# A graph-attention and expert kernel: edges shifted by 64 slots, node state in one array, and a first stage in another order

### Which function is being tuned?

```python
x = x + gnn(_layernorm(x), edge_index)          # x: 1250 x 1024, 40000 edges, dst sorted ascending
x = x + ffn(_layernorm(x))                      # product keys, top 8 of 2048 experts, and a gated MLP

# gnn
x = x * jax.lax.rsqrt(mean(x * x) + EPS) * rms_w
x = x @ W_down                                  # 1024 -> 256
src = concatenate([src, arange(n)]); dst = concatenate([dst, arange(n)])
xl = (x @ Wl).reshape(n, 4, 64); xr = (x @ Wr).reshape(n, 4, 64)
msg = xl[src] + xr[dst]
e = einsum('ehd,hd->eh', where(msg > 0, msg, 0.2 * msg), att)
m = segment_max(e, dst); p = exp(e - m[dst])
alpha = p / (segment_sum(p, dst)[dst] + 1e-16)
out = segment_sum(alpha[..., None] * xl[src], dst)
return out @ W_up                               # 256 -> 1024
```

### Which lines change?

Host side, the edges are padded in front by 896 slots and not by 960. The node state (sums and maxima) is one array with both halves of the heads side by side, in SBUF and in DRAM, so it is saved by one transfer of rows of 1,056 bytes where four were used, two of them with pieces of 8 bytes, and read back by one transfer for each group where two were used. In the first stage VectorE's statistics and normalising of group 0 come ahead of the table, the statistics of the other groups are made one group at a time among the rest of the work, and the copies of z, xl and xr out of PSUM go from VectorE to ScalarE. TensorE begins to project when the table's results have been read from PSUM.

```diff
+        nodes = slot4[:, KH * D:].rearrange("p (t a s) -> p t a s", t=NT + 1, a=2)
+        acc_all = nodes[:, :, :, 0:HEADS // 2 * SLOT].rearrange("p t a (i s) -> p t a i s", s=SLOT)
+        m_all = nodes[:, :, :, HEADS // 2 * SLOT:ST]
...
-        state_dram = nc.dram_tensor("state_rows", (2, ROWS, ST), F32, kind="Internal").ap()
+        state_dram = nc.dram_tensor("state_rows", (ROWS, 2, ST), F32, kind="Internal").ap()
...
             def sp_front(at, after, then, far):
                 sp_edges(at)
-                for a in range(2):
-                    rows = state_dram[a, :, :].rearrange("(t p) s -> p t s", p=P)
-                    sp.dma_start(rows[:, :, 0:HH * SLOT], acc_all[:, :, a * HH:(a + 1) * HH, :].rearrange("p t h s -> p t (h s)")).then_inc(state_stored, 16)
-                    sp.dma_start(rows[:, :, HH * SLOT:ST], m_all[:, :, a * HH:(a + 1) * HH]).then_inc(state_stored, 16)
+                sp.dma_start(state_dram.rearrange("(t p) a s -> p t (a s)", p=P), nodes.rearrange("p t a s -> p t (a s)")).then_inc(state_stored, 16)
                 sp_edges(after)
...
             for g in range(NG):
-                for a in range(2):
-                    sp.dma_start(acc_all[:, 2 * g:2 * g + 2, a * HH:(a + 1) * HH, :].rearrange("p t h s -> p t (h s)"),
-                                 state_dram[a, 2 * g * P:(2 * g + 2) * P, 0:HH * SLOT].rearrange("(t p) n -> p t n", p=P)).then_inc(acc_back[g], 16)
+                sp.dma_start(nodes[:, 2 * g:2 * g + 2, :, :].rearrange("p t a s -> p t (a s)"),
+                             state_dram[2 * g * P:(2 * g + 2) * P, :, :].rearrange("(t p) a s -> p t (a s)", p=P)).then_inc(acc_back[g], 16)
...
+            def act_projected(g):
+                act.wait_ge(xlr_ps, g + 1)
+                t2 = slice(2 * g, 2 * g + 2)
+                act.activation(xl[:, t2, 0:HID], ps[:, 5:7, 0:HID], ACT.Copy).then_inc(xlr_ready, 1)
+                act.activation(xr[:, t2, :], ps[:, 5:7, HID:2 * HID], ACT.Copy).then_inc(xlr_ready, 1)
+
+            act_deviations(0)
+            act_turned_x(0)
+            act_deviations(1)
+            for g in range(NG):
+                act_z(g)
+                if g + 2 < NG:
+                    act_deviations(g + 2)
+                if g + 1 < NG:
+                    act_turned_x(g + 1)
+                act_projected(g)
...
             last.then_inc(wdn_scaled, 1)
-            dve_statistics(list(range(1, NG)))
+            dve.wait_ge(bnd_ps, 1)
+            kc = ck[0:NCH, :]
...
+            dve_statistics([1])
+            dve.wait_ge(bnd_ps, 4)
...
+            dve.sem_inc(bnd_ready, 1)
+            dve_normalised(1)
...
+            for g in range(NG):
+                if g + 2 < NG:
+                    dve_statistics([g + 2])
+                    dve_normalised(g + 2)
                 dve_linear_scores(g)
...
+            pe.wait_ge(bnd_ready, 5)
             pe.wait_ge(wdn_scaled, 1)
-            with pe.Fori(0, NG - 1) as g:
+            for g in range(NG):
                 pe_z(g)
-                pe_turn_x(g + 1)
+                if g + 1 < NG:
+                    pe_turn_x(g + 1)
                 pe_xlr(g)
-            pe_z(NG - 1)
-            pe_xlr(NG - 1)
...
-    front = -len(src) % 1024
+    front = -len(src) % 1024 // 128 * 128
```

More of the change, by code:

```diff
@@ L84, in gnn_then_peer_ffn @@
         xs = sb("xs", [P, NT, D])
-        slot4 = sb("slot4", [P, (NT + 1) * HEADS * SLOT + KH * D])
-        acc_all = slot4[:, KH * D:].rearrange("p (t h s) -> p t h s", t=NT + 1, h=HEADS)
+        slot4 = sb("slot4", [P, (NT + 1) * 2 * ST + KH * D])
+        nodes = slot4[:, KH * D:].rearrange("p (t a s) -> p t a s", t=NT + 1, a=2)
+        acc_all = nodes[:, :, :, 0:HEADS // 2 * SLOT].rearrange("p t a (i s) -> p t a i s", s=SLOT)
+        m_all = nodes[:, :, :, HEADS // 2 * SLOT:ST]
         wup_s = slot4[:, 0:KH * D].rearrange("p (k n) -> p k n", k=KH)
@@ L121, in gnn_then_peer_ffn @@
         att_b = carve(KH * HEADS).rearrange("p (k h) -> p k h", k=KH)
-        m_all = carve((NT + 1) * HEADS).rearrange("p (t h) -> p t h", t=NT + 1)
         visits = carve(2 * (MAXV + 1), I32).rearrange("p (a v) -> p a v", a=2)
@@ L286, in gnn_then_peer_ffn @@
         xl_ready = sem("xl_ready")
+        xlr_ready = sem("xlr_ready")
         attb_zero = sem("attb_zero")
@@ L487, in rows_at @@
             def rows_at(b):
-                return [state_dram[a, bass.ds(b, WN), :] for a in range(2)]
+                return [state_dram[bass.ds(b, WN), a, :] for a in range(2)]
             def load_state(b):
@@ L508, in sp_front @@
                 sp_edges(far)
-                sp.wait_ge(state_stored, 64)
+                sp.wait_ge(state_stored, 16)
             def sp_both(at, before, after, then, far):
@@ L514, in sp_both @@
                 store_state(before.v - 1, b_out)
-                sp.wait_ge(state_stored, 32 * before.v + 96)
+                sp.wait_ge(state_stored, 32 * before.v + 48)
                 sp.sem_inc(sp_turn, 1)
@@ L523, in sp_last @@
                 store_state(at.v - 1, b_out)
-                sp.wait_ge(state_stored, 32 * at.v + 96)
+                sp.wait_ge(state_stored, 32 * at.v + 48)
                 sp.sem_inc(sp_turn, 1)
@@ L527, in sp_last @@
                 store_state(at.v, b_in)
-                sp.wait_ge(state_stored, 32 * at.v + 128)
+                sp.wait_ge(state_stored, 32 * at.v + 80)
                 sp.sem_inc(sp_turn, 1)
@@ L632, in _, with act_deviations, act_turned_x, act_z @@
             act.sem_inc(xnt_ready, 1)
-            for n, t in enumerate((slice(0, 2), slice(2, NT))):
-                act.wait_ge(var_ready, 2 * n + 1)
+            def act_deviations(g):
+                t = slice(2 * g, 2 * g + 2)
+                act.wait_ge(var_ready, 2 * g + 1)
                 act.activation(nrm[:, 1, t], nrm[:, 0, t], ACT.Sqrt).then_inc(sd_ready, 1)
-                act.wait_ge(var_ready, 2 * n + 2)
+                act.wait_ge(var_ready, 2 * g + 2)
                 act.activation(nrm[:, 3, t], nrm[:, 2, t], ACT.Sqrt).then_inc(sd_ready, 1)
[L639 to L642, removed]
+            def act_turned_x(g):
                 act.wait_ge(xnt_ps, g + 1)
                 act.activation(xnt.rearrange("p k c -> p (k c)"), banks(0, 4), ACT.Copy).then_inc(xnt_ready, 1)
+            def act_z(g):
+                act.wait_ge(zt_ps, g + 1)
+                act.activation(zt.rearrange("p k c -> p (k c)"), banks(4), ACT.Copy).then_inc(zt_ready, 1)
+            def act_projected(g):
[13 more added lines that the diff above has]
+                act_projected(g)
             act.wait_ge(sz_ready, 1)
@@ L811, in _, with dve_statistics @@
             dve.sem_inc(bnd_ready, 1)
+            def dve_statistics(groups):
+                t0, t1 = 2 * groups[0], 2 * groups[-1] + 2
+                for g in groups:
+                    dve.wait_ge(x_in[g], 16)
+                    if g == NG - 1:
+                        dve.wait_ge(x_tail, 16)
+                    for t in (2 * g, 2 * g + 1):
+                        for a in range(2):
+                            dve.bn_stats(stats[:, t, a, :], xs[:, t, a * 512:a * 512 + 512])
+                dve.drain()
+                for t in range(t0, t1):
+                    dve.bn_aggr(meanvar[:, t, :], stats[:, t, :, :].rearrange("p a s -> p (a s)"))
+                dve.drain()
+                n = nrm[:, :, t0:t1]
+                dve.tensor_scalar(n[:, 0, :], meanvar[:, t0:t1, 1], 1e-5, None, ALU.add).then_inc(var_ready, 1)
+                dve.wait_ge(sd_ready, t0 + 1)
+                dve.reciprocal(n[:, 1, :], n[:, 1, :])
+                dve.drain()
+                dve.tensor_tensor(n[:, 2, :], n[:, 1, :], n[:, 1, :], ALU.mult)
+                dve.drain()
+                dve.tensor_tensor(n[:, 2, :], n[:, 2, :], meanvar[:, t0:t1, 1], ALU.mult)
+                dve.drain()
+                dve.tensor_scalar(n[:, 2, :], n[:, 2, :], 1e-6, None, ALU.add).then_inc(var_ready, 1)
+                dve.wait_ge(sd_ready, t0 + 2)
+                dve.reciprocal(n[:, 3, :], n[:, 3, :])
+                dve.drain()
+                dve.tensor_tensor(n[:, 3, :], n[:, 3, :], n[:, 1, :], ALU.mult)
+                dve.drain()
@@ new lines, in dve_normalised, with dve_linear_scores @@
+            def dve_normalised(g):
+                if g > 0:
+                    dve.wait_ge(xnt_ps, g)
+                for i in range(2):
+                    t = bass.ds(2 * g + i, 1)
+                    last = dve.tensor_scalar(xn[:, i, :], xs[:, t, :].rearrange("p o d -> p (o d)"),
+                                             meanvar[:, t, 0], nrm[:, 3, t], ALU.subtract, ALU.mult)
+                last.then_inc(xn_ready, 1)
+            def dve_linear_scores(g):
+                t2 = bass.ds(2 * g, 2)
+                dve.wait_ge(xlr_ready, 2 * g + 1)
+                dve.tensor_tensor(self_m, xl[:, t2, 0:HID], att_lin.rearrange("p (o n) -> p o n", o=1).broadcast_to((P, 2, HID)), ALU.mult)
```

(104 more changed lines are left out.)

### What does the profiler show before the change?

The page is one execution under the profiler, slowest core; times in us unless marked ns, Lnnn a source line. Parts: engine busy times, 40 slices in busy tenths (PEclk is TensorE's granted clock), DMA queues, the critical chain, the costliest instruction groups (busy, mean ns, idle before and its releaser), DMA issues.

```text
span 1676.1 us, 26752 instructions
## 1 busy us (share of the span) xinstructions
PE 1430.1 (85%) x8510; PEld 979.3 (58%) x8510; DVE 1124.8 (67%) x3331; ACT 393.0 (23%) x628; POOL 431.4 (26%) x421
## 2 busy tenths in 40 slices
PE   3953888787778787467999999979999999999997
PEld 1741555555545554334877877765767676767673
DVE  6762676767677675445477686867767686777773
ACT  0101454555455444212211121110100000000000
POOL 1004788888888887000000000000000000000000
PEclk9986889999999998778999999989999999999999
DMA  5027555555555558160100002331032121010121
GB/s 199 0 84 138 153 151 161 144 160 148 161 144 159 146 163 116 24 230 0 65 15 14 28 14 79 119 117 57 28 107 79 56 81 56 28 57 29 57 104 47
DMA packets 89310, 155.71 MB, mean 93 GB/s; under 512 B 28140, under 2 KB 55532, under 8 KB 89264
## 3 DMA queue, kind: packets, MB, share of 16 engines
q1 hardware_dynamic: 68144, 91.47, 17.0%
q0 software_dynamic: 21120, 63.66, 14.8%
HBM read 136.03 MB, written 19.05 MB: 93 GB/s over the span
## 4 chain that ended last, share of the span: by engine, by line
PE 51%; DVE 3%; PEld 1%; issue 1%; ACT 1%; DMA 0%; DVEq 0%; SPq 0%; PEldq 0%; ACTq 0%
PE ps L1589 16%; PE ps L1571 14%; PE ps L1532 12%; PE ps L1554 3%; PE ps L1499 3%; PE ps L1541 1%; PE ps L1580 1%; DVE arena L1261 1%; DVE arena L1269 1%; PEld ps L1571 1%; PE ps L1508 1%; PEld ps L1554 0%; ACT arena L720 0%; DVE xs L1127 0%; DVE xs L1287 0%
## 5 line engine op out<-in xcount | busy, mean ns | idle before, releaser
L1589 PE MATMUL ps<-slot,arena 128*128 128x512 f32 x480 | 212.3, 601 | 5.3 <-DVE arena L1281 2.9
L597 POOL DMA_INDIRECT slot<-xl_rows,arena x176 | 203.8, 1158 | 50.2 <-issue 48.6
L597 POOL DMA_INDIRECT arena<-xl_rows,arena x176 | 201.4, 1145 | 50.5 <-issue 48.6
L1571 PE MATMUL ps<-arena,slot 128*128 (+2 forms) x960 | 206.6, 376 | 2.9 <-ACT arena L771 2.9
L1571 PEld LDWEIGHTS ps<-arena,slot 128*128 128x128 f32 x960 | 182.5, 191 | 23.6 <-issue 3.7
L1261 DVE SCALAR_TENSOR_TENSOR arena<-arena 128x128 f32<-128x128 f32 x640 | 171.5, 346 | 12.6 <-DMA arena<-comp_rows 8.8
L1589 PEld LDWEIGHTS ps<-slot,arena 128*128 128x128 f32 x480 | 92.5, 193 | 116.1 <-issue 112.5
L1269 DVE SCALAR_TENSOR_TENSOR arena<-arena 128x128 f32<-128x128 f32 x480 | 136.8, 347 | 8.9
L1532 PE MATMUL ps<-arena,slot 128*128 (+2 forms) x640 | 136.7, 374 | 2.2 <-ACTq L377 2.2
L1532 PEld LDWEIGHTS ps<-arena,slot 128*128 128x128 f32 x640 | 121.5, 190 | 15.9 <-ACTq L377 2.6
L1287 DVE TENSOR_TENSOR xs<-xs,ps 128x2048 f32 (+1 forms) x20 | 45.8, 2288 | 126.2 <-PE ps L1589 125.8
(11 more groups left out here) (242 smaller groups left out, 2079.7 us busy)
## 6 DMA issues: line engine op xcount, KB each, us to landing
arena<-comp_rows SPq DMA_DIRECT2D x40, 576.5 KB, 3.7
arena<-in_dst SPq DMA_DIRECT2D x44, 512.0 KB
slot<-in_down_t POOLq DMA_DIRECT2D x3, 2048.0 KB, 8.7
slot<-in_up POOLq DMA_DIRECT2D x3, 2048.0 KB, 10.3
comp_rows<-arena SPq DMA_DIRECT2D x10, 576.5 KB, 3.0
xs<-in_x SPq DMA_DIRECT2D x4, 1024.0 KB, 10.4
out<-xs SPq DMA_DIRECT2D x4, 1024.0 KB
state_rows<-arena SPq DMA_DIRECT2D x90, 33.0 KB
```

What stands on the lines that cost most here:

```text
L597: pool.indirect_dma_start(gath[u][:, t, :], None, xl_dram[:, :], bass.IndirectOffsetOnAxis(ap=idx[u][:, t:t + 1], axis=0)).then_inc(g_in[u ...
L1571: last = pe.matmul(banks(6, 2)[:, j * GT:j * GT + n], dn_s[q][:, k, j * P:(j + 1) * P], hg[:, k, :], start=(k == 0), stop=(k == KD - 1))
L1589: last = pe.matmul(banks(2 + 2 * i + n), v_t[:, b, i * P:(i + 1) * P], up_s[q][:, b, n * 512:(n + 1) * 512], start=(b == 0), stop=(b == EB ...
```

### How fast was the old version?

| | before |
|---|---|
| measured time, median | 1681.43 us |
| profiled execution: its time, its span | 1678.09 us, 1676.1 us |
| TensorE busy, share of the span | 1430.1 us, 85% |
| VectorE busy | 1124.8 us, 67% |
| ScalarE busy | 393.0 us, 23% |
| GpSimd busy | 431.4 us, 26% |
| xl_rows gathers on GpSimd (L597) | 2 x 176 |
| TensorE's granted clock over the span | 0.937 |

### What was predicted before the run?

It took TensorE to bound the first and experts' stages, and GpSimd's nearly gapless gathers to pace the middle one. 49 + 10 + 2.5 + 9 is 70.5 us off 1681.4: 1611 us, range 1598 to 1626.

### What happened to the run time?

Faster: a run takes 5.3% less time than it did.

The kernel after took 1588.96 us (median of three, 1588.52 to 1593.45) against 1681.43: a ratio of 0.9467 (95% interval 0.943 to 0.9505), 92.5 us less by the medians.

What follows compares the result with a forecast made beforehand.

Steps and rivals of the forecast that it cites:

- the visits: Middle stage, each one chunk of 1,024 edges against one window of 64 nodes: four fewer were to save 49 us.
- the first stage: Stage bound by TensorE, about 13 us per pair of tiles: earlier projection, no statistics wait and ScalarE's copies save 9 us.
- the saving of the state: Start of the middle stage: one contiguous write cuts GpSimd's 14.4 us wait for indices to 4, saving 10 us.
- the read back: Start of the third stage: one joined read per pair of tiles shortens ten issues of 5.0 us, saving 2.5 us.
- each visit costs a full pace: Middle stage: GpSimd issues eight gathers in about 11.4 us nearly without a gap, so padding costs the same; 12.6 us each.
- four visits at 12.2 us: Middle stage: one turn of four fewer, at the pace without the stall for the second one's indices, saves 49 us.
- Forty visits: Middle stage: shifting the edges by 64 slots makes chunks straddle fewer windows, taking the count from 44 to 40.
- The way to the other side: Middle and first stages: count rounds back to 44 and VectorE's statistics hold TensorE up: 1687 us; slower 0.02.
- the forecast 36: First stage: with x ahead of the table, TensorE's first projection starts near 36 us where it started at 41.3.
- VectorE kept pace only just: First stage: VectorE gets 6.5 us more statistics a pair but loses its copies, and just keeps TensorE's pace.
- The third and the expert stages: After the middle stage: the experts' stages, bound by TensorE, don't change; the third stage gains only 2.5 us at its start.

### Why was the prediction right in direction and too small?

The kernel took 1588.96 us where 1611 us were forecast. By landmarks in the profiles, the visits with their end gave 65.0 us where 49 were forecast, the first stage 14.5 where 9 were, the saving of the state 12.1 where 10 were, and the read back 1.2 where 2.5 were.

**The main cause, and the step that failed: the empty visits cost more than their pace.** The forecast said that each visit costs a full pace even if its edges are padding, and took four visits at 12.2 us, 49 us. The shift of the edges alone made the kernel 61.9 us faster. Of this, 47.6 us are four visits at GpSimd's pace of 11.9 us, which the forecast had nearly right. The rest comes from the last three of the 44 visits, which were empty and whose 3 x 1,024 gathers all read row 0 of xl. Such a packet took 0.50 us where one of spread rows took 0.16; the DMA engines were busy 93 to 97% of the time, VectorE waited up to 13.9 us for the state of the next visit to be stored and read back beside them, and 45.1 us passed from the last gather to the end of the visits, against 28.3 after the change. The gathers themselves saved 48.2 us and this stretch 16.8. The kernel before, with its 44 visits kept and only the padding's source indices taken from real edges, took 1662.80 us against 1677.68, 14.9 us less, and that stretch fell to 28.8 us. That removes the same cost without removing a visit, so the cost is that of the repeated row, and not of the empty windows' state nor of the loop's end. The forecast judged the padding by the time that GpSimd takes to issue its gathers, which did not depend on the rows here (the last gather was issued at 664.7 us with the repeated row and at 665.8 with spread ones). It did not look at when they land, though the DMA row of the page before, with an 8 in the slice ahead of 670 us where the slices of the other visits have a 5, gave a hint. Its 12.2 us a visit were also an average over the whole stage, with the slow end in it: 540.4 us less the wait of 14.4, over the 43 steps from the first visit to the last. Without the 16.8 us it would have been 11.8, close to the 11.9 at which GpSimd issued.

**Forty visits: right, but assumed.** The gathers fell from 2 x 176 to 2 x 160. The forecast took the count of 40 without counting. Counted from the inputs, a single chunk of the kernel before, the last one, spanned 64 nodes and needed a second visit, which made 41 and by the rounding 44. The way to the other side, in which the count stays at 44, did not occur.

**The saving of the state: right, a little small.** The forecast gave 10 us to GpSimd's wait of 14.4 us for the second visit's indices. The wait fell to 2.1 us in the whole change, and to none with the state array changed alone, which took 1662.83 us, 13 to 15 us less than before (by the ratio and by the medians). The mechanism was as forecast: the index load stood in SyncE's queue behind the saving, whose fourth transfer and the load itself held the queue for 14.4 us together. That the 8-byte pieces and not the four times larger number of pieces did this is not shown.

**The read back: oversized.** It was put at 2.5 us, the halved issue time. The issues did fall from 5.0 to 2.5 us, but the first use by VectorE comes 7.9 us after the first of them before and 6.8 us after the change, since it waits for the data of all groups and these land later behind the last issue (4.6 us in the chain of waits, 3.2 before). It is worth 1.2 us.

**The first stage: mechanism right, undersized, 14.5 us where 9 were forecast.** TensorE's first projection started at 33.1 us and not at the forecast 36 (41.3 before), which is 3 us of the miss. The first group then took 14.0 us to the start of the second projection, against 18.2 before, 4.2 us where 3 were forecast: with the statistics of group 1 ready in time, TensorE did not wait 2.6 us for VectorE ahead of the second turning, which itself took 1.9 us and not 3.5. The groups after that gave only 0.2 us (59.5 to 98.2 us before, 47.0 to 85.6 after). TensorE's last wait, for the copy of z, fell from 1.8 to 0.7 us once ScalarE made it, and another 0.8 us came behind TensorE's last matmul. VectorE kept pace only just, as forecast: in two groups of 13.3 and 13.0 us it was busy 10.8 and 11.1 us and waited for others under 1 us, and TensorE waited 1.1 and 0.7 us for ScalarE's copy of the turned x, which stands behind VectorE's statistics in ScalarE's order. The new order alone took 1662.27 us, 15.4 us less than before, so nothing of it was lost behind.

**The third and the expert stages: no gain, as forecast.** From VectorE's start of the third stage to the end, the profiled executions took 957.4 us before and 965.7 after. Of these 8.3 us, 2.9 could be read: the 64 first matmuls of the query projection took 17.0 us at a granted clock of 0.83 and not 14.1 at 1.00. Two other executions after were 4.5 and 4.9 us shorter than the profiled one, at a granted clock of 0.948 and not 0.940. So the profiled execution was a slower one in these stages, and the rest of the 8.3 us is not explained. The gain by the third stage, 92.8 us by the landmark, is near the 92.5 us of the medians.

### What carries over to other kernels?

Padding of an indexed load is not free work and not even average work: here indices that all name one row made each packet take three times as long and delayed the small transfers of the state beside them. Give padding the indices of real, spread rows, or align the work so that it falls away; and price a visit by when its data lands, not by how fast it is issued. When a queue carries both a transfer of many small pieces and the first index load of the next unit of work, read the queue's own rows: nothing covered that wait here, as the engine behind it set the pace.

### What did the runs show of the hardware that was not expected?

- Gathers of one repeated row of DRAM took 0.50 us a packet against 0.16 for spread rows, at the same count and size (1.19 and 1.12 MB in 15 us). Why a repeated row is slower is not shown. The first visit has 960 of its 1,024 indices at 0 before the change and 896 after it, and was not tried with others; around its gathers the DMA engines were busy 83% and 80% of 14 us, with the saving of the state in the same stretch.
- Four transfers of 1,408 pieces each (520, 8, 520 and 8 bytes), issued one behind the other, held their queue for 0.6, 0.9, 2.8 and 9.1 us, and the small load behind them for 5.3; in another run of the same code the last two took 3.1 and 11.1 us. One transfer of 1,408 rows of 1,056 bytes held the queue for 0.58 us, and the load behind it for 0.33. Whether the size of the pieces or their number counts was not tried. By the Trainium skill, "DMA: Bandwidth & Descriptors", section "Specifications", transfers under 512 B are below line rate; the traces agree in direction, as in the 14 us from the start of the visits the DMA engines moved 133 GB/s at a busy share of 0.83 before the change and 196 GB/s at 0.80 after it, with the first visit's gathers in both.
